# A decoder layer on eight cores: attention products reassociated, encoder and routing by token halves

## What was changed

- The context arrives transposed. Its two token halves are added and subtracted ("folded"), so the even frequencies come from the sum and the odd ones from the difference. Keys are projected by wk first, and transformed after that by a 128-wide folded table ("dftk").
- Values are projected from the folded context too, and multiplied by the folded output weight ("vo") before the lags are known. The block matrix is applied last, in full precision without split; so is the inverse transform.
- Tokens of x come in another order, undone on the host; the scan reads and writes with a stride.
- GpSimd folds wo and the context of sequence 1, and makes the remainders of dft and wo, no longer those of idft.
- Weights lie in memory by partition. The expert weights are loaded after the attention.
- The encoder runs as 16 units of 256 tokens, all of sequence 0 first, and the router of sequence 0 runs inside it.

The core of the diff (semaphore waits, buffer addresses and the matching edits on the other engines are cut):

```diff
+                def context_folded(b, i):
+                    nc.gpsimd.tensor_tensor(cf[b][:, :, i], cin[b][:, :, 0:P], cin[b][:, :, P:], FOLD[i]).then_inc(s["cf"], 1)
+                def output_folded(i):
+                    nc.gpsimd.tensor_tensor(wo_folds[i], wo_parts[:, :, 0], wo_parts[:, :, 1], FOLD[i]).then_inc(s["wo_folded"], 1)
...
-        POOL_ORDER = "wk0 wk1 wv0 wv1 wq0 wq1 idft wo enc0 enc1 dec0 dec1".split()
+        POOL_ORDER = "wk1 wv0 wv1 dft wq0 wq1 wo0 wo1 enc0 enc1 dec0 dec1".split()
...
                 def keys_transformed(b):
-                    transform(ctx_hl, DK[b], s["dk_made"], ("ctx_hi", (b + 1,)), ("ctx_lo", (b + 1,)))
+                    for i in range(2):
+                        pe.wait_ge(s["k_lo"], 2 * b + i + 1)
+                        products([(bank[FK[b][i]][:, :], [(lambda k, i=i: dftk[:, k, i], lambda k, i=i: kf[:, k, i])])],
+                                 MOVING_LAST, s["fk_made"], ...)
...
-                def mixed(b):
-                        products([(bank[5 + i][:, c * P:(c + 1) * P],
-                                   [(lambda k, c=c: vT[:, k, c, i * P:(i + 1) * P], lambda k, c=c: bds[:, k, c, :])]) for c in range(C)],
-                                 MOVING_LAST, s["o_made"], None, ("bd_lo", (b + 1,)), None, ("v_lo", 2 * b + 2))
-                def attended(b):
-                        return nc.tensor.matmul(bank[WO[b][i]][:, :], oN[:, k, 2 * (f % TT) + f // TT, i * P:(i + 1) * P], wo[:, w, f, :],
-                                                start=first, stop=last)
+                def values_out(b, c):
+                    products([(bank[VO[b][c]][:, :], [(lambda k, i=i: v[:, k, i, c * P:(c + 1) * P], lambda k, i=i: wo[:, k, TT * e + i, :])
+                                                      for i in range(TT)])],
+                             STATIONARY_LAST, s["vo_made"], ("v_hi", halves(2 * b)), ("v_lo", halves(2 * b)))
+                def attended(b):
+                    for i in range(TT):
+                        for e in range(2):
+                            c = 2 * i + e
+                            mm = nc.tensor.matmul(bank[ATT[b][i]][:, :], bd[:, b, c].rearrange("p h d -> p (h d)"), vo[:, b, c], start=e == 0, stop=e == 1)
...
-                c_transposed(0)
                 second_transposed()
+                ssm_in(1)
                 ssm_out(0)
-                keys_transformed(0)
-                ssm_in(1)
+                ssm_out(1)
                 keys(0, 0)
                 keys(0, 1)
-                ssm_out(1)
                 values(0, 0)
+                keys_transformed(0)
                 values(0, 1)
+                keys(1, 0)
+                keys(1, 1)
                 queries_transformed(0)
                 keys_transformed(1)
                 queries(0)
-                c_transposed(1)
-                keys(1, 0)
-                keys(1, 1)
+                values_out(0, 0)
+                queries_transformed(1)
+                values_out(0, 1)
+                values_out(0, 2)
+                values_out(0, 3)
                 correlated(0)
-                queries_transformed(1)
                 queries(1)
                 values(1, 0)
                 values(1, 1)
                 correlated(1)
-                mixed(0)
+                values_out(1, 0)
+                values_out(1, 1)
                 attended(0)
-                mixed(1)
+                values_out(1, 2)
+                values_out(1, 3)
                 attended(1)
                 tokens_transposed(0)
...
+        units = [(k, tokens) for tokens in token_halves for k in range(HK)]
...
+                encode(10)
+                router(0)
+                encode(11)
+                code(8)
+                code(9)
+                encode(12)
+                logits(0)
```

More of the change, by code:

```diff
@@ L389, in _ @@
[L389 to L395 removed]
+                for rows in (lower, upper):
+                    sp.wait_ge(s["fk_made"], 2 * B)
+                    sp.dma_start(c2s_raw[rows, 1], t["L0_ffn_c2s_w"]).then_inc(s["c2s_in"], 16)
@@ L397, in _ @@
+                sp.dma_start(flat(s2c_raw), t["L0_ffn_s2c_w"]).then_inc(s["s2c_in"], 16)
+                sp.wait_ge(s["att_made"], B * TT)
+                for rows in (lower, upper):
+                    sp.dma_start(e1a_raw[rows, :], t["L0_ffn_e_w1"]).then_inc(s["e1a_in"], 16)
+                sp.dma_start(e2_raw[:, :, MOE:], e2d).then_inc(s["e2_in"], 16)
                 for i in range(GT - 1):
@@ L752, in share @@
+                weight("e2")
+                rates(10)
+                weight("dec0")
+                rates(11)
+                weight("c2s")
+                rates(12)
+                rates(13)
+                rates(14)
+                shared(0)
+                rates(15)
+                weight("dec1")
+                cont(1)
+                spread_rounded(0)
                 def share(e):
@@ L928, in keys, with projected @@
-                def keys(b, r):
+                def projected(out, src, w, done, rounded, rest, weight):
+                    products([(out, [(lambda k, f=f: src(k, f), lambda k, f=f: w[:, k, f, :]) for f in range(C)])], STATIONARY_LAST, done, rounded, rest, weight)
+                def keys(b, i):
                     if b:
-                        pe.wait_ge(s["fxk_lo"], 2 * b + r + 1)
-                    projected(wk, FK[b][r], r, s["fk_made"], ("fxk_hi", halves(2 * b)), ("fxk_lo", halves(2 * b)), "wk")
+                        pe.wait_ge(s["v_lo"], 2)
+                    else:
+                        pe.wait_ge(s["w_hi"], hi_at("wk1"))
+                    projected(bank[KEY[b][i]][:, :], lambda k, f: cT[:, k, f, i], wk, s["k_made"],
+                              ("cT_hi", (2 * b + i + 1,)), ("cT_lo", (2 * b + i + 1,)), "wk")
@@ L947, in values @@
-                    products([(bank[3 + i][:, c * S:(c + 1) * S],
-                               [(lambda k, f=f, k0=2 * i + c: wv[:, k, f, k0 * P:(k0 + 1) * P], lambda k, f=f: cT[:, k, f, :]) for f in range(C)])
-                              for c in range(2)], MOVING_LAST, s["v_made"])
+                    if b:
+                        pe.wait_ge(s["fxq_lo"], 2 * B)
+                    else:
+                        pe.wait_ge(s["w_hi"], hi_at("wv1"))
+                        pe.wait_ge(s["xT_lo"], 4)
@@ L1004, in tokens_transposed, with encode @@
                             mm.then_inc(s["gT_made"], 1)
-                def encode(k, tokens, terms, sequence=None, done=None):
+                def encode(n):
+                    k, tokens = units[n]
+                    sequence, first = divmod(n, HK)
                     here = slice(k * P, (k + 1) * P)
-                    for i, j in terms:
+                    if n == 0:
+                        ready("enc0")
+                        ready("enc1")
+                        pe.wait_ge(s["vo"], B * C)
+                    elif n == 2:
+                        pe.wait_ge(s["z2"], TT)
+                    elif n >= 4:
+                        pe.wait_ge(s["sg"], n - 3)
+                    for i, j in MOVING_LAST:
@@ L1010, in encode @@
                         for c in range(C):
-                            if sequence is not None and c % 2 == 0 and i == 0:
+                            if not first and c % 2 == 0 and i == 0:
                                 pe.wait_ge(s[("gT_hi", "gT_lo")[j]], 2 * sequence + c // 2 + 1)
-                            mm = nc.tensor.matmul(enc_bank(k, tokens)[:, tokens], enc[i][:, c, here], gT[:, j, c, tokens],
+                            mm = nc.tensor.matmul(enc_bank(n)[:, tokens], enc[i][:, c, here], gT[:, j, c, tokens],
@@ L1014, in encode, with code @@
                                                   start=(i, j, c) == (0, 0, 0), stop=j == 1 and c == C - 1)
-                    if done is not None:
-                        mm.then_inc(done, 1)
+                    mm.then_inc(s["enc_made"], 1)
+                def code(n):
+                    k, tokens = units[n]
+                    if n == 0:
+                        ready("s2c")
+                    out, rates = bank[S2C[n // HK]][:, tokens], slots[2 + k % 2]
+                    pe.wait_ge(s["sg_hi"], n + 1)
+                    chain(out, [(w[:, k, :], rates[:, 0, tokens]) for w in (s2c_hi, s2c_lo)], None, k == 0, False)
+                    pe.wait_ge(s["sg_lo"], n + 1)
+                    chain(out, [(s2c_hi[:, k, :], rates[:, 1, tokens])], s["s2c_step"], False, k == HK - 1)
@@ new lines, in router @@
+                def router(h):
+                    pe.wait_ge(s["k2"], h + 1)
+                    pe.wait_ge(s["k1_lo"], h + 1)
+                    if h:
+                        pe.wait_ge(s["ct_lo"], h)
+                    else:
+                        pe.wait_ge(s["prep_lo"], PREP_LO)
+                        pe.wait_ge(s["late_cleared"], 6)
+                    tokens = token_halves[h]
```

(117 more changed lines are left out.)

868 lines of the change are left out of this document (430 added, 438 removed).

## What the kernel has to compute

```python
# 1: a diagonal state-space recurrence over the tokens, then LayerNorm twice
x = layernorm(x + ssm_sublayer(x))
# 2: autocorrelation attention, 16 heads of 32 channels
Q, K, V = x @ wq, ctx @ wk, ctx @ wv             # heads x 32 channels x 256 tokens
corr = irfft(rfft(Q) * conj(rfft(K)))            # over the tokens
top_vals, top_idx = top_k(corr, 5)               # per channel
w = softmax(top_vals)
out = sum_i w_i * V[(t - top_idx_i) % 32]        # a roll over the 32 channels of the head
x = layernorm(x + out @ wo)
# 3: encoder, router and experts, decoder
spikes = sigmoid(x @ enc_w + enc_b)              # 512 -> 1024
cont = spikes @ s2c_w + s2c_b                    # 1024 -> 64
probs = softmax(relu(cont @ r_w1 + r_b1) @ r_w2 + r_b2)   # 8 experts, the 2 best are kept
moe_out = sum_e share_e * (relu(cont @ e_w1[e] + e_b1[e]) @ e_w2[e] + e_b2[e])
x = layernorm(x + layernorm(sigmoid(sigmoid(moe_out @ c2s_w + c2s_b) @ dec_w + dec_b)))
```

## Where the time went without the edit

| what | us |
|---|---|
| median of three runs | 212.65 (211.14 to 214.12) |
| profiled execution, its own time | 210.72 |
| its span on the slowest core | 208.9 |
| TensorE busy | 189.7 (91%) |
| VectorE busy | 152.7 (73%) |
| ScalarE busy | 117.7 (56%) |
| GpSimd busy | 81.7 (39%) |

### Profiler output for the unedited kernel

The page is one execution under the profiler, slowest core; times in us unless marked ns, Lnnn a source line. Parts: engine busy times, 40 slices in busy tenths (PEclk is TensorE's granted clock), DMA queues, the critical chain, the costliest instruction groups (busy, mean ns, idle before and its releaser), DMA issues.

```text
span 208.9 us, 2904 instructions; the slowest of 8 cores (204.4 to 208.9 us)
## 1 busy us (share of the span) xinstructions
PE 189.7 (91%) x1062; PEld 160.6 (77%) x1062; DVE 152.7 (73%) x292; ACT 117.7 (56%) x192; POOL 81.7 (39%) x62
## 2 busy tenths in 40 slices
PE   6869999999995699999999999899999999999950
PEld 5646977997784489968799989867788877878940
DVE  2265799987899988999683772379898794576664
ACT  3475359686783003352768994675977738912220
POOL 2005828999979219401010000441786710012221
PEclk9995799999999889999999999999999999999995
DMA  4999999400159209999300000000000000001111
GB/s 154 255 309 180 332 311 345 171 5 0 48 98 222 37 14 205 240 220 295 141 3 0 2 0 3 0 0 0 0 6 0 0 0 0 3 0 50 50 41 61
DMA packets 12558, 19.84 MB, mean 95 GB/s; under 512 B 2688, under 2 KB 4928, under 8 KB 12544
## 3 DMA queue, kind: packets, MB, share of 16 engines
q1 hardware_dynamic: 12304, 19.53, 34.7%
q10 hardware_dynamic: 144, 0.10, 0.1%
q0 software_dynamic: 96, 0.03, 0.1%
HBM read 18.58 MB, written 1.05 MB: 94 GB/s over the span
## 4 chain that ended last, share of the span: by engine, by line
PE 59%; DVE 16%; POOL 11%; DMA 4%; issue 4%; SPq 3%; ACT 2%; POOLq 0%; DVEq 0%
PE bank L847 32%; PE bank L1013 11%; PE bank L837 10%; DMA xin<-in_x_dram 4%; POOL wq L440 3%; DVE x_hl L1245 3%; PE bank L976 3%; DVE tix L1369 2%; PE bank L900 2%; DVE top L1368 1%; POOL rstd L427 1%; POOL wo L440 1%; POOL xb L418 1%; POOL wv L440 1%; DVE fx L1245 1%
## 5 line engine op out<-in xcount | busy, mean ns | idle before, releaser
L440 POOL TENSOR_TENSOR dec_lo<-dec_raw,dec_hi 128x2048 fp32r<-128x2048 f32 x2 | 9.2, 4612 | 31.1 <-DVE act L1245 23.4
L1013 PE MATMUL bank<-gT,enc_hi 128*128 128x256 f32 (+1 forms) x104 | 18.7, 310 | 0.3 <-ACT gT L528 0.3
L431 POOL TENSOR_TENSOR rstd<-var,mhalf 128x1 f32<-128x1 f32 x8 | 4.4, 552 | 33.3 <-DVE var L1569 33.3
L1013 PEld LDWEIGHTS bank<-gT,enc_hi 128*128 128x128 f32 x104 | 14.9, 191 | 1.4 <-DVE x L1405 0.6
L1245 DVE TENSOR_TENSOR act<-sig,act 128x512 fp32r<-128x512 f32 (+1 forms) x11 | 7.1, 643 | 11.5 <-ACT sig L735 11.4
L837 PE MATMUL bank<-wq,fx 128*128 128x512 f32 x48 | 13.5, 436 | 2.2 <-DVE fx L1245 2.0
L837 PEld LDWEIGHTS bank<-wq,fx 128*128 128x128 f32 x48 | 9.9, 212 | 5.2 <-DVE fx L1245 2.6
L847 PE MATMUL bank<-k,e1b 128*128 128x512 f32 (+1 forms) x36 | 13.4, 380 | 0.5 <-DVE k L1496 0.5
L1533 DVE SCALAR_TENSOR_TENSOR eh<-bank,eh 128x512 fp32r<-128x512 f32 x16 | 10.7, 686 | 3.5 <-ACT eh L763 3.4
L427 POOL TENSOR_TENSOR rstd<-var,mhalf 128x2 f32<-128x2 f32 x6 | 4.7, 780 | 21.6 <-DVE var L1280 21.6
L847 PE MATMUL bank<-k,e1a 128*128 128x512 f32 (+1 forms) x36 | 12.9, 367 | 0.0
(11 more groups left out here) (240 smaller groups left out, 555.6 us busy)
## 6 DMA issues: line engine op xcount, KB each, us to landing
enc_raw<-in_L_ffn_enc_w_dram SPq DMA_DIRECT2D x2, 1024.0 KB, 13.2
e1a_raw<-in_L_ffn_e_w_dram SPq DMA_DIRECT2D x2, 1024.0 KB, 11.6
dec_raw<-in_L_ffn_dec_w_dram SPq DMA_DIRECT2D x2, 1024.0 KB, 15.7
cin<-in_ctx_dram SPq DMA_DIRECT2D x2, 512.0 KB, 13.3
wk_raw<-in_L_xattn_wk_dram SPq DMA_DIRECT2D x1, 1024.0 KB, 11.9
wv_raw<-in_L_xattn_wv_dram SPq DMA_DIRECT2D x1, 1024.0 KB, 17.3
wq_raw<-in_L_xattn_wq_dram SPq DMA_DIRECT2D x1, 1024.0 KB, 18.1
wo_raw<-in_L_xattn_wo_dram SPq DMA_DIRECT2D x1, 1024.0 KB, 15.5
```

The lines of the kernel that those rows point to most:

```text
L431: nc.gpsimd.tensor_tensor(rstd2[:, k, i:i + 1], var2[:, k, i:i + 1], mhalf[:, 0:1], ALU.pow).then_inc(s["rstd2"], 1)
L440: nc.gpsimd.tensor_tensor(lo, raw, hi, ALU.subtract).then_inc(s["pool_lo"], 1)
L1013: mm = nc.tensor.matmul(enc_bank(k, tokens)[:, tokens], enc[i][:, c, here], gT[:, j, c, tokens], start=(i, j, c) == (0, 0, 0), stop=j == 1 ...
```

## Timing with the edit

New time over old: 1.0576, so slower.

| what | before | after |
|---|---|---|
| median, us | 211.89 (210.94 to 214.12) | 235.67 (225.41 to 237.66) |
| ratio of the times, with its 95% interval | 1 | 1.0576 (1.0359 to 1.0792) |
| profiled execution, its own time, us | 210.72 | 225.41 |
| spans of its eight cores, us | 204.4 to 208.9 | 217.3 to 223.6 |
| mean granted clock of the cores | 0.964 to 0.989 | 0.938 to 0.967 |

The change made the kernel slower by about 6%. The median after is mostly of executions in which a whole die ran at a lower clock; the ratio leaves them out and rests, after the change, on 222.09 and 225.41 us, and all times given further down leave them out too.

What follows compares the result with a forecast made beforehand. TensorE was taken to bound the attention where fed, with GpSimd and VectorE deciding when. From 212.65 us, minus 8 (3 + 1.2 + 4), plus 4, minus 0.5, it predicted 208.0 us, range 202.0 to 213.5.

Steps and rivals of the forecast that it cites:

- The tail gets 3 us shorter: Attention's tail: mixing and output product of sequence 1 (3.14 and 5.57 us) leave it; 3 us taken off 9.4.
- Most of the 4.4 us that TensorE stands idle from 58 to 70.9 us, and a wait for the last lags, go away: in all a gain of 8: Attention: fewer precision remainders on VectorE and ScalarE save 1.2 us of lag wait and about 4 idle; with the tail, 8.
- GpSimd's longer queue costs 4 us: Before the first real part: GpSimd gets about 10 us more and 5 less, delaying value-output products; 4 us charged.
- The encoder by halves is neutral: Encoder: more, smaller instructions cost time but fill the router's wait; zero net.
- The second input arrives earlier, 0.5 us: Loads at the front: contiguous loads bring the second input earlier, a further gain of 0.5 us.
- Slower if GpSimd held the value-output products 7 us and the first stages gained nothing: Slower case: GpSimd's longer queue delays all value-output products 7 us, first stages gain nothing; about 214 us; chance of slower 0.14.

## Review

### Why the prediction was wrong

**What happened.** The kernel became slower by 5.8% (3.6 to 7.9%) because the new order of the first 58 us feeds TensorE worse, not because of the attention's tail, which became shorter. On one core the first query product came at 57.84 instead of 42.89 us and the first transposes of the encoder at 107.61 instead of 97.80, which is 9.8 of 13.4 us lost; the encoder and what follows it lost the other 3.6. Three things meet in front.

- VectorE's norm chain of the first sequence is late. Its first sum moved from 17.48 to 28.10 us and its last statistics from 30.4 to 42.0, behind the second scan and the remainders of a weight, the state and the context. Both the new place in VectorE's order and the waits of the next point delay it: with GpSimd held back the sum came at 24.38 us on this core. Before the change TensorE could bridge this time with transforms of the context that needed only a 256 KB table. Keys projected first need a 1 MB weight and its remainders, and their first product began at 28.39.
- VectorE and GpSimd work at the same time, and instructions of VectorE that read two tensors from SBUF, the on-chip memory, last until GpSimd's instruction is over and their own time more: a 256-column scan 2.88 us, and 0.69 when GpSimd was held back. The kernel before had such waits too, further back (a pair of remainders of the normed x took 5.68 us instead of 1.28, and TensorE waited 1.9 us for it); now they stand at the head of the chain.
- TensorE, fed in pieces, was granted a clock of 0.59, 0.72 and 0.83 in the stretches 15 to 25, 25 to 35 and 35 to 55 us, where it had 1.00 before. That is a mixture of its two levels, 1.2 and 2.4 GHz. Twelve products of 512 columns that both kernels have took 698 ns each there instead of 427. In those 40 us the deficit is worth 10 us at full clock on this core (5.1 on its neighbour, which was no faster), and 4.7 us more stood idle.

These losses don't add to 9.8, since TensorE has less to do up to its first query product (the second sequence's key projection is new there, but transforms are 128 wide and the context is not transposed), and since clock and waits replace each other. How clock and waits hang together is shown in part: filler products raised the clock from 0.66 to 0.87 in the first of these stretches on one core, the wait for the state's remainder from VectorE grew from 1.2 to 3.0 us, the clock of the two next stretches fell to 0.78 and 0.83, and the median core gained only 1 to 2 us. With GpSimd held back and no filler at all the clock was 1.00 there on three cores and 0.51 to 0.66 on the other five. The Trainium skill, page "TensorE: Matmul & The Clock Gate", section "What's actually happening", says that the array's clock is gated according to how busy TensorE has recently been; the traces agree, with 0.66 without and 0.87 with the filler products.

**How much is shown.** With GpSimd held back, fillers, and the values' remainders ahead, all together, the ratio to the kernel before fell from 1.058 to 1.033, and the times from 222 to 225 us to 218 to 219. So about 5 us came back on the slowest core, and 3 to 4 of about 12 on the median core. Of these, holding GpSimd back is worth 2 to 3: with it taken out of this kernel alone, the times were 220.1 to 222.2 us. In both comparisons the intervals of the ratios overlap and the times themselves don't. The cause that was taken for the rest of the loss in this front, the chain from the sum with x to the transformed queries, was still late there (statistics at 39.8 us, first query product at 55.99), and no kernel was run that cured it. Its share of the last 3% is argued, not shown. That the clock is not the rest can be read from cores at a like clock: those with a mean of 0.972 or more took 206.3 us (median) before the change, 213.4 with GpSimd held back alone and 215.1 with all these edits. Some 7 us remain at full clock, and the edits of the order and the fillers show no gain there. This compares cores picked by their clock, and is weaker than an experiment.

**Point by point.**

- *The tail gets 3 us shorter.* Right. From the end of the last inverse transform to the token transposes it was 17.2 us and became 14.4: 2.8 saved. The full-precision products, 592 ns in the record, hid as foreseen; TensorE still waits 2.1 us for the normalised tokens.
- *Most of the 4.4 us that TensorE stands idle from 58 to 70.9 us, and a wait for the last lags, go away: in all a gain of 8.* This is the step that failed. The idle time did go, down to 1.6 us, but as the work of the stretches before it had slipped into that time. The sum took the 58 us ahead of it as unchanged, although the change puts different operations at the head of every engine's queue there. From the first query product to the token transposes the new kernel takes 49.8 us where the old one took 54.9, which had the second key projection and its context transposes inside; this part is no slower, and it starts 15 us late, at 57.84 instead of 42.89 us. The term put a gain of 5 where about 10 were lost by the token transposes.
- *GpSimd's longer queue costs 4 us, as the value-output products wait for the folded output weight.* The queue did grow (busy 81.7 to 90.2 us) and the folded weight's remainder, 4.76 us, stands in the chain of waits, but TensorE waited 0.7 us for it. GpSimd harmed another engine earlier: it slowed VectorE.
- *The encoder by halves is neutral.* Missed by about 3.5 us, a second step that failed, and a smaller one. After the token transposes the new kernel took 110.2 us and the old one 106.6 on the same core. The stage starts at a clock of 0.68 (107.6 to 113 us), waits of 1.5 us for remainders of activations and 1.2 for the experts' input stand there (0.3 and 0.5 before), and TensorE is busy for 98.8 us instead of 97.3. How these share it was not taken apart by a run.
- *The second input arrives earlier, 0.5 us.* Right: before the change TensorE waited for it on all eight cores, 0.5 to 2.8 us, and after it 0.6 to 0.7 us on two and not at all on six. It bought nothing, with VectorE late behind it. The very first loads went the other way: the transposes of the first input waited 1.3 to 4.0 us for memory on six cores, where none had waited over 0.6, so part of the late front may come from there. No run tested it.
- *Slower if GpSimd held the value-output products 7 us and the first stages gained nothing.* The second half of the condition was the right place. The mechanism was another one, and the size far too small: the first stages lost.

### What to carry to other kernels

When a change reorders products at the start of a kernel, walk each engine's queue from zero in the new order and write down when the item that starts the longest chain (here a sum for a norm) comes out; a chain that was early by luck of the order is lost without any row of the old profile showing it. A busy TensorE is no sign of health: read the granted clock, and the mean time of products of one shape, beside the busy time. Where VectorE reads two SBUF tensors on a path that counts, see what GpSimd does in the same microseconds; starting GpSimd later can make a kernel faster.

### What was not expected of the hardware

- VectorE beside GpSimd: the 256-column scan took 2.88 us, a 1,024-element remainder from two SBUF tensors 3.32, a 512-element one 2.81; with GpSimd held back they took 0.69, 1.20 and 0.68. A pair of 512-element sums with one input in PSUM, TensorE's result memory, took 1.28 us with GpSimd at work or not. The Trainium skill, page "GPSIMD Engine Reference", section "Key points", says that GpSimd shares its SBUF interfaces with VectorE and that instructions with two SBUF inputs contend; the trace agrees. Here the price is an addition of 2.1 to 2.2 us, not a factor: each of the three lasted until GpSimd's 1,024-element instruction (2.4 us) was over, and its own time more. A small instruction pays as much: in the kernel with all the edits of the front, a 128x2 step of the statistics took 2.09 us instead of 0.17 and ended at 30.31 us, GpSimd's weight remainder at 30.28.
- Who pays is the one that comes second. GpSimd's 1,024-element remainder, which began 0.03 us before VectorE's scan, took 2.36 us, and 2.41 when it ran later. In the kernel before it was the other way round once: VectorE's 1,024-element remainder of the context began at 37.19 us and took 1.21, and GpSimd's pair of weight remainders that began at 37.20 took 5.85 instead of 4.77.
- The clock can be low while TensorE is busy: on one core it paused for 0.55, 1.12 and 0.35 us between 12 and 17 us and for 0.68 us at 24.8, and in the stretch from 25 to 35 us, in which it was busy for 9.50 of 10 us, the mean clock was 0.72.
